# Four pieces of a fused graph network kernel on one core: count blocks turned beside the attention edges, projections inside the hops, scaled one-hots, clearing among the fetches

### What is the reference?

```python
# L2, called twice: conv(x, W1, b1), prelu, then conv(h, W2, b2) + x, prelu
xt = x @ W
m = segment_sum(xt[src], dst) * Binv[:, None]
out = segment_sum(m[dst], src) * Dinv[:, None] + b
# L3
src = node_in[edge_src]; s0 = src[:, :64]; s1 = src[:, 64:].reshape(-1, 64, 3)
a0 = edge_attr[:, 0:1]; a1 = edge_attr[:, 1:4]
out0 = alpha * (einsum('ei,io->eo', s0 * a0, w_00_0) + inv_sqrt3 * einsum('eim,em,io->eo', s1, a1, w_11_0))
out1 = alpha * (einsum('ei,io,em->eom', s0, w_01_1, a1) + einsum('eim,io->eom', s1 * a0[:, :, None], w_10_1))
messages = concat(out0, out1) * msg_rad(edge_len_emb)
agg = segment_sum(messages, edge_dst) / 4
```

### What was edited?

- The clearing pieces 6 to 25 are issued among the fetches of the sorted edges, one after every fifth group, and without a wait for the piece before. The fetch registers are loaded for four groups at once.
- The blocks of AT are turned, copied and stored to AM in the loop over L1's edges, 6.25 blocks a group, in banks 0 and 1, which that loop uses for turning one-hots.
- The steps of h0's first part are issued among a0's projections. Those of a1 and l3 are issued within h1, h2 and h3, as soon as a part of five windows is done, in banks 5 to 7.
- In L3 the one-hot is scaled by the four coefficients (three on ScalarE, one on VectorE), and TensorE multiplies the rows as gathered by four scaled one-hots, where there were three matmuls with one one-hot. The ring of gathers has five places in place of three.

```diff
-GATHERS = {"k0": 5, "k1": 5, "l1": 6, "l3": 3}
+GATHERS = {"k0": 5, "k1": 5, "l1": 6, "l3": 5}
...
-        rt = [GP.alloc_register(f"e0_pool{j}") for j in range(4)]
+        rt = [GP.alloc_register(f"e0_pool{j}") for j in range(16)]
         with GP.If_eq(in_order, 0):
             for i in range(G):
-                GP.reg_load(rt, e0.bitcast(I)[0:1, 4 * i:4 * i + 4])
+                if i % 4 == 0:
+                    GP.reg_load(rt, e0.bitcast(I)[0:1, 4 * i:4 * i + 16])
                 for j in range(4):
                     if fetch_mine("pool", i, j):
-                        first = GP.snap(rt[j], min_val=0, max_val=R2 - 128)
+                        first = GP.snap(rt[4 * (i % 4) + j], min_val=0, max_val=R2 - 128)
                         GP.dma_start(PA[:, 4 * i + j, :], SW[bass.ds(first, 128), :]).then_inc(fetched[2 + i % 2].sem, 16)
+                if i % 5 == 4:
+                    clear([5 + i // 5])
         GP.end_ifs()
-        clear(range(5, PIECES))
+        with GP.If_ne(in_order, 0):
+            clear(range(5, PIECES))
+        GP.end_ifs()
         GP.dma_start(every[NODES:TABLE].rearrange("(p c) -> p c", p=128),
                      zero[:, 0:(TABLE - NODES) // 128]).then_inc(table_clear.sem, 16)
 
@@ -797,10 +817,9 @@
         for k in range(4):
             GP.wait_ge(*y_out[k](len(range(k, W, 4))))
...
+        for k in range(4):
+            SY.wait_ge(*counted[k](KG - (k == 3)))
+        for n in range(4 * W + 2):
+            if n < 4 * W:
+                if n >= 4:
+                    SY.wait_ge(*block_turned("l1", 2 * (n - 4) + 2))
+                u, first, _ = blocks(2 * n)
+                nb = 7 if n % 4 == 0 else 6
+                SY.dma_start(COUNTS[:, n % 4, 0:128 * nb],
+                             AT[128 * u:128 * (u + 1), 128 * first:128 * (first + nb)]).then_inc(left_in[n % 4].sem, 16)
+            if n >= 2:
+                for f in (2 * n - 4, 2 * n - 3):
+                    u, first, nb = blocks(f)
+                    SY.wait_ge(*block_copied("l1", f + 1))
+                    SY.dma_start(AM[128 * first:128 * (first + nb), 128 * u:128 * (u + 1)].rearrange("(b p) s -> p b s", p=128),
+                                 AMT[:, f % 4, 0:nb, :]).then_inc(am_out[f % 4].sem, 16)
+
...
@@ -2105,9 +2133,29 @@
...
+
+        def turn_blocks(f):
+
+            n, nb = f // 2, blocks(f)[2]
+            P.wait_ge(*left_in[n % 4](n // 4 + 1))
+            if f % 2:
+                P.wait_ge(*onehot_t("l1", n + 2))
+            elif f:
+                P.wait_ge(*block_copied("l1", f))
+            else:
+                P.wait_ge(*onehot_t("l1", 1))
+            for k in range(nb):
+                c = 128 * (4 * (f % 2) + k)
+                mm = P.transpose(bank[(n + f % 2) % 2][:, 128 * k:128 * (k + 1)], COUNTS[:, n % 4, c:c + 128], ident)
+            mm.then_inc(block_turned.sem, 1)
+
         for it in range(G + 4):
             if it + 1 < G:
+                if it >= 1:
+                    P.wait_ge(*block_copied("l1", min(2 * it - 1, 8 * W)))
                 turn_onehot("l1", it + 1, OH8[:, (it + 1) % 8, :], ident)
+            if it < 4 * W:
+                turn_blocks(2 * it)
...
+            if it < 4 * W:
+                turn_blocks(2 * it + 1)
...
+        def copy_blocks(f):
+            _, _, nb = blocks(f)
+            S.wait_ge(*block_turned("l1", f + 1))
+            if f >= 4:
+                S.wait_ge(*am_out[f % 4](f // 4))
+            S.activation(AMT[:, f % 4, 0:nb, :], bank[(f // 2 + f % 2) % 2][:, 0:128 * nb].rearrange("p (b s) -> p b s", s=128),
+                         ACT.Copy).then_inc(block_copied.sem, 1)
+
         for it in range(G + 4):
             if it + 1 < G:
                 copy_onehot("l1", it + 1)
+            if it < 4 * W:
+                copy_blocks(2 * it)
             i = it - 1
...
+            if it < 4 * W:
+                copy_blocks(2 * it + 1)
...
+        S.activation(XS[:, w, :], bank[6 + w % 2][:, 0:256], ACT.Copy).then_inc(taken.sem, 1)
+
+    def blocks(f):
+
+        q, second = f // 2 % 4, f % 2
+        first = (0, 7, 13, 19)[q]
+        return f // 8, first + 4 * second, (3 if q == 0 else 2) if second else 4
...
-        for r in range(2):
-            name = f"a{r}"
-            for w in range(W + 1):
-                if w < W:
-                    P.wait_ge(*ready(name, w + 1))
-                    if w >= 2:
-                        P.wait_ge(*copied(name, w - 1))
-                    turn(name, w, (HX if r else H)[:, w, :], bank[w % 2])
-                if w >= 1:
-                    u = w - 1
-                    P.wait_ge(*copied(name, u + 1))
-                    if u >= 2:
-                        P.wait_ge(*taken(name, u - 1))
-                    proj(XT[:, u % 2, :], WB if r else WA, 256, bank[2 + u % 2]).then_inc(projected.sem, 1)
-            P.wait_ge(*taken(name, W))
-            for h in (2 * r, 2 * r + 1):
-                hop(h)
-
-
...
+        P.wait_ge(*block_copied("l1", 8 * W))
...
+        for w in range(W + 2):
             if w < W:
-                P.wait_ge(*ready("l3", w + 1))
-                if w >= 2:
-                    P.wait_ge(*copied("l3", w - 1))
-                for k in range(4):
-                    src = H[:, w, 0:64] if k == 0 else H[:, w, 64:256].rearrange("p (i m) -> p m i", m=3)[:, k - 1]
-                    mm = P.transpose(bank[w % 2][0:64, k * 128:(k + 1) * 128], src, ident)
-                mm.then_inc(turned.sem, 1)
-            if w >= 1:
-                u = w - 1
-                P.wait_ge(*copied("l3", u + 1))
-                if u >= 2:
-                    P.wait_ge(*y_copied("l3", u - 1))
-                for k in range(4):
-                    mm = P.matmul(bank[2 + u % 2][:, k * 128:(k + 1) * 128], XT3[0:64, u % 2, k * 128:(k + 1) * 128],
-                                  (W0 if k == 0 else W1c)[0:64, :], start=True, stop=True)
-                mm.then_inc(projected.sem, 1)
+                turn_a(0, w)
+            if 1 <= w <= W:
+                project_a(0, w - 1)
+            if w >= 2:
+                P.wait_ge(*taken("a0", w - 1))
+                hop_products(0, 0, w - 2)
+        for h in range(4):
+            if h:
+                P.wait_ge(*hop_out(HOPS[h - 1], W))
+            for part in range(1 if h == 0 else 0, 5):
+                for u in range(W):
+
+                    k, step = divmod(u - 6, 3)
+                    if 0 <= k < 5 and step < 2:
+                        if h == 1 and part:
+                            (turn_a, project_a)[step](1, 5 * part - 5 + k)
+                        elif h == 2 and part == 0:
+                            (turn_a, project_a)[step](1, 20 + k)
+                        elif h == 3 and part:
+                            if step == 0 and part == 1 and k == 0:
+                                P.wait_ge(*w11_scaled("l3", 1))
+                            (turn_l3, project_l3)[step](5 * part - 5 + k)
+                    if h == 2 and part == 0:
+                        P.wait_ge(*taken("a1", u + 1))
+                    hop_products(h, part, u)
+
+
+        for w in range(20, W + 1):
+            if w < W:
+                turn_l3(w)
+            if w > 20:
+                project_l3(w - 1)
+        P.wait_ge(*hop_out("h3", W))
...
+        def turn_a(r, w):
+            P.wait_ge(*ready(f"a{r}", w + 1))
+            if w >= 1:
+                P.wait_ge(*copied(f"a{r}", w))
+            turn(f"a{r}", w, (HX if r else H)[:, w, :], bank[5])
+
+        def project_a(r, w):
+            P.wait_ge(*copied(f"a{r}", w + 1))
+            if w >= 2:
+                P.wait_ge(*taken(f"a{r}", w - 1))
+            proj(XT[:, w % 2, :], WB if r else WA, 256, bank[6 + w % 2]).then_inc(projected.sem, 1)
...
+                    if w % 5 == 4:
+                        V.wait_ge(*hop_out(name, w + 1))
+                        end2(w // 5, h // 2)
...
+                S.activation(YB[:, u % 4, :], bank[6 + u % 2][:, :], ACT.Copy).then_inc(y_copied.sem, 1)
+                S.wait_ge(*y_copied("l3", u + 1))
+                S.dma_start(YT[u * 128:(u + 1) * 128, :], YB[:, u % 4, :]).then_inc(y_out[u % 4].sem, 16)
...
         for i in range(G):
-            if i >= 3:
-                GP.wait_ge(*weighed("l3", i - 2))
-                GP.wait_ge(*weights_in("l3", i - 2))
-            gather("l3", i, YT, 512, isrc, o_q)
+            if i >= 5:
+                GP.wait_ge(*summed("l3", i - 4))
+            gather("l3", i, YT, 512, isrc, o_w + 256)
...
+            S.wait_ge(*onehot("l3", i + 1))
+            if i >= 4:
+                S.wait_ge(*summed("l3", i - 3))
             for k in range(4):
-                S.activation(MSG[:, j, k, :].rearrange("p (m o) -> p m o", m=4), r_[:, k, :, 0, :], ACT.Copy,
-                             scale=cc[:, k, 0:1])
-            for k in (2, 3):
-                for m_ in range(3):
```

(176 more changed lines are left out.)

80 lines of the change are left out of this document (16 added, 64 removed).

### What does the profiler show before the change?

One profiled execution on the slowest core, in us unless ns is written; L12 is line 12 of the kernel. 1 busy time (PEld: TensorE's weight loads), 2 busy tenths in 40 slices (PEclk: granted clock), 3 DMA queues, 4 the chain that ended last, 5 costly groups with the idle time before them and its releaser, 6 DMA issues.

```text
span 5576.6 us, 67903 instructions
## 1 busy us (share of the span) xinstructions
PE 4109.8 (74%) x18955; PEld 3095.6 (56%) x18955; DVE 3043.7 (55%) x6566; ACT 1575.2 (28%) x4698; POOL 3739.9 (67%) x3065
## 2 busy tenths in 40 slices
PE   4446663666975665599696767699999999887775
PEld 3323332444653333366465444478888888767774
DVE  6567777886166665788514888720001000168887
ACT  1112222662222222477221111133201000045553
POOL 4267778888866777888885777787788300037774
PEclk9765666998996566699895888899999999969998
DMA  5689995663238999476421111279965555446665
GB/s 146 218 283 302 303 301 110 161 163 47 1 57 275 309 311 285 100 169 145 70 1 25 30 30 30 37 165 244 213 154 115 153 151 153 123 136 193 195 189 142
DMA packets 677926, 869.44 MB, mean 156 GB/s; under 512 B 273077, under 2 KB 482020, under 8 KB 677432
## 3 DMA queue, kind: packets, MB, share of 16 engines
q0 software_dynamic: 297488, 385.75, 30.2%
q1 hardware_dynamic: 290098, 429.36, 25.6%
q10 hardware_dynamic: 89974, 49.94, 3.0%
HBM read 645.18 MB, written 219.58 MB: 155 GB/s over the span
## 4 chain that ended last, share of the span: by engine, by line
PE 34%; POOL 20%; issue 15%; DVE 13%; DMA 13%; ACT 4%; DVEq 1%; POOLq 1%; SPq 0%; ACTq 0%
POOL arena L739 20%; PE bank L2147 19%; DVE arena L1142 5%; DMA VE<-arena 4%; DMA arena<-KVT,arena 4%; PE bank L2067 3%; PE bank L1878 3%; PE bank L2077 3%; DMA arena<-YT,arena 2%; DMA ATT<-arena 2%; PE bank L2160 1%; DVE arena L1271 1%; ACT arena L1804 1%; PE bank L2202 1%; ACT arena L1808 1%
## 5 line engine op out<-in xcount | busy, mean ns | idle before, releaser
L2147 PE MATMUL bank<-arena 128*128 128x256 f32 x5000 | 1103.5, 380 | 7.8 <-DMA arena<-AM 6.3
L739 POOL DMA_INDIRECT arena<-KVT,arena x832 | 822.4, 988 | 310.5 <-issue 240.3
L2147 PEld LDWEIGHTS bank<-arena 128*128 128x128 f32 x5000 | 941.9, 190 | 132.5 <-issue 6.5
L739 POOL DMA_INDIRECT arena<-YT,arena x416 | 444.4, 1068 | 698.2 <-DMA YT<-arena 571.8
L792 POOL DMA_INDIRECT arena<-ATTR,arena x416 | 655.1, 1575 | 150.8 <-issue 150.8
L762 POOL DMA_INDIRECT sc<-arena x391 | 654.2, 1673 | 126.0 <-issue 114.2
L776 POOL DMA_INDIRECT ATT<-arena x391 | 651.7, 1667 | 127.0 <-issue 114.3
L1974 PE MATMUL bank<-arena 128*128 128x273 f32 x1664 | 456.8, 412 | 167.9 <-DVE arena L1271 117.9
L739 POOL DMA_INDIRECT arena<-X1T,arena x416 | 406.4, 977 | 172.6 <-issue 125.9
L2011 PE MATMUL bank<-arena 128*128 x832 | 319.3, 384 | 247.2 <-ACT arena L1660 199.8
L1224 DVE TENSOR_TENSOR arena<-arena,bank 128x256 f32<-128x256 f32 x832 | 293.9, 416 | 349.9 <-DMA arena<-KVT,arena 347.2
(11 more groups left out here) (306 smaller groups left out, 7151.1 us busy)
## 6 DMA issues: line engine op xcount, KB each, us to landing
VE<-arena SPq DMA_DIRECT2D x208, 512.0 KB, 5.3
arena<-VE SPq DMA_DIRECT2D x208, 512.0 KB, 3.6
arena<-ATT SPq DMA_DIRECT2D x250, 320.0 KB, 3.3
arena<-AM SPq DMA_DIRECT2D x250, 320.0 KB, 2.9
ATT<-arena POOLq DMA_DIRECT2D x25, 1600.0 KB, 5.8
AM<-arena ACTq DMA_DIRECT2D x125, 192.0 KB, 3.9
AM<-arena ACTq DMA_DIRECT2D x125, 128.0 KB
arena<-KVT,arena POOLq DMA_INDIRECT x832
```

The lines of the kernel that those rows point to most:

```text
L739: GP.indirect_dma_start(out=ring[:, i % n, k, :], out_offset=None, in_=table, in_offset=bass.IndirectOffsetOnAxis(ap=idx[:, 4 * i + k:4 * ...
L2147: mm = P.matmul(bank[j][:, 0:256], left[:, 128 * j:128 * (j + 1)], right[:, u, :], start=(u == 0), stop=(u == W - 1))
```

### How long did it take before?

| | us |
|---|---|
| median of three runs | 5588.27 (5570.69 to 5596.99) |
| the profiled execution: its own time, its span | 5577.76, 5576.6 |
| busy: TensorE matmul, its weight loads | 4109.8 (74%), 3095.6 (56%) |
| busy: GpSimd, VectorE, ScalarE | 3739.9 (67%), 3043.7 (55%), 1575.2 (28%) |
| chain that ended last: TensorE, GpSimd, issue, VectorE, DMA | 34%, 20%, 15%, 13%, 13% of the span |

### What happened to the run time?

Run time went down by 3.6%.

The changed kernel takes 5384.55 us (median) where the kernel before takes 5586.02 us: a ratio of 0.9639, with a 95% interval from 0.961 to 0.9668. That is 3.6% faster. The profiled execution took 5384.78 us, with a span of 5383.6 us. One of the four executions of the changed kernel took 12513.02 us; it is left out of the ratio, and no trace shows why it was slow.

What follows compares the result with a forecast made beforehand. It took TensorE to bound the hops, VectorE's norms a0, and gathers L1's and L3's edges. Terms of -74 - 40 - 10 - 43 - 40 + 25 - 15 = -197 us gave 5390 us, 5305 to 5475 in 8 of 10 cases.

Steps and rivals of the forecast that it cites:

- seven terms: Stage-by-stage changes summed by the prediction: -74 - 40 - 10 - 43 - 40 + 25 - 15 = -197 us.
- turning the 625 count blocks: In hop h0, bound by TensorE: turning costs 74 us there and leaves h0, a gain of 74 us.
- The charge of 25 us on L1's edges: L1's edges, bound by gathers: blocks add 106 us of TensorE and couple it to ScalarE, charged 25 us.
- The two shared banks: L1's loop, strongest way to the other side: ring of turned blocks and one-hots waits in a circle, adding 156 us.
- Issuing h0's first part among the projections ahead of it (a0): In a0, paced by VectorE's norms: the first fifth of h0, 54 us, fills its waits, perhaps 40 us net.
- Clearing the table of counts among the fetches of the edges: At the start: VectorE's 51 us wait goes, but the pieces delay the fetches on shared DMA engines; gain 40 us.
- The projections before h2 (a1), moved into h1: In h1: the 36 us of a1 come down to their matmuls, a gain of about 10 us.
- L3's projections, moved into h3: Of 98 us, about 30 stay as matmuls in h3 and 25 as a tail, a gain of 43 us.
- L3's edges: The stage took 580 us; VectorE's work falls but gathers at over 5 us a group remain; gain 15 us.
- The added matmul passes: In L3's edges: TensorE gets eight passes a tile for six, weighed within the stage's gain of 15 us.

### Why was the prediction right?

The forecast of 5390 us met 5384.55, and its main mechanisms held. That it met within 6 us is luck: five of its seven terms were off by 8 to 25 us, some too high and some too low, and the misses cancelled.

The main cause is that turning the 625 count blocks left hop h0, the first of L2's four products, which TensorE bounds, and went to a stage that GpSimd's gathers bound, the loop over L1's edges. With that part alone in the kernel before, the time fell from 5588.1 to 5507.1 us: 81 of the 201 us of the whole change, the largest part. Turning cost h0 75 us (345 us against 270 for a plain hop; 74 were forecast).

**The charge of 25 us on L1's edges, for the blocks' time on TensorE and for two banks shared with ScalarE, was the mis-sized term: it measured 0.** GpSimd takes 532 us from the first to the last of L1's 416 gathers, 1.28 us each, before and after the change. TensorE waited 167.5 us for VectorE's sums in that stage before, and 100.2 us after. With every block turned twice the gathers still took 534.9 us and the kernel 5392.2. The two shared banks made no circle either: TensorE's waits for ScalarE's copies there come to 25 us in the changed kernel, the longest 3.3 us. TensorE's busy time rose by 47 us for 107 us of block records, because its other records became shorter: the granted clock, a mean of the two levels 1.2 and 2.4 GHz, rose from 0.83 to 0.91 as TensorE idled less, and to 0.94 with the blocks turned twice. This is the direction of the Trainium skill's "TensorE: Matmul & The Clock Gate", Part 1, where the clock follows the engine's activity; the trace agrees. No run held the clock at 0.83; by an estimate from these rows TensorE would then have been busy for about 511 us (393.8, and 107.2 x 0.91 / 0.83) of the stage's 581, so there would have been room even so.

**Issuing h0's first part among the projections ahead of it (a0) was put at 40 us of its 54 and gave 22 to 24.** The step that failed was the size of the idle time to be filled. TensorE works without a break only from 22 us after L1's sums on, when VectorE has normed the first windows. From there a0 took 52 us by itself, and TensorE's own turning and projecting, 1.08 us a window, fills 27 of them; about 25 are left. With both there, TensorE works 3.2 us a window without a gap and becomes the limit itself. With that part put back behind a0 the kernel took 5409.4 us and the stretch 344.5 us in place of 320.3.

**Clearing the table of counts among the fetches of the edges was put at 40 us and gave 27 to 32.** VectorE's wait of 51.2 us for the end of the clearing went. But the fetches issued by SyncE ended 16.5 us later (258.7 us for 242.2) with the pieces beside them, and VectorE got its edges 14.0 us later (260.2 us for 246.2). Then it waited 5.9 us for a scan on TensorE and ScalarE which the wait for the clearing had covered before. So its next step came 31.3 us earlier (277.1 us for 308.4), which is 51.2 less 14.0 less 5.9, and L1's first gather 31.8 us earlier. The prediction had foreseen the contention and taken 11 us off for it; the wait behind it wasn't in its sum. With the clearing moved alone the kernel before took 5552.4 us in place of 5580.7. The Trainium skill says in "DMA: Bandwidth & Descriptors", "Issuing engines are not separate DMA queues", that queues of different engines share the same DMA engines; the later fetches agree with it.

**The projections before h2 (a1), moved into h1, were forecast at 10 us and gave 9.2. L3's projections, moved into h3, were put at 43 us and gave 30:** h3 grew by 34 us where 30 were counted, the tail after it takes 30 us where 25 were, and the stretch that the two replace was 94 us, not 98.

**L3's edges were put at 15 us and gave 26, 23 of them between the first and the last gather, for a reason that the prediction didn't have.** It was right that gathers bound the stage. But a gather instruction itself became shorter, 1013 ns for 1068, because VectorE runs fewer operations that read two SBUF tensors, two a group of edges in place of three. With two such products a group put back, to no other purpose, the gathers took 1064 ns and the kernel 5413.4 us; with reductions of the same length that read one tensor they took 1004 ns and 5390.6 us. The added matmul passes, which the prediction weighed, didn't matter: GpSimd went on gathering without a pause, and TensorE waited 51.9 us for gathered rows. The deeper ring of gathers had no part in it between the first and the last gather, since GpSimd's idle time between them is the same in both kernels (126.4 and 126.5 us); it was not tried by itself.

### What carries over to other kernels?

Move work out of a stage that its engine bounds into one that another engine paces, and price it there by the pacing engine's gaps, not by the moved work's own time: 107 us of matmul records cost nothing beside gathers, while filling idle time with the products of the next hop gave half the forecast where it made TensorE the new limit. A wait that is taken away can uncover a shorter one behind it, here 5.9 us behind 51.2. When two stages are merged, add up the work of the engine that does both before taking their overlap as won. Where GpSimd's gathers set the pace, look at what VectorE reads meanwhile, even if VectorE is half idle.

### What did the runs show of the hardware?

A VectorE operation that reads two SBUF tensors can hold up a gather instruction of GpSimd that starts under it. In the kernel before, the median gather of L3 took 946 ns, and 155 of the 416 took over 1000. One of them in the timeline, with the VectorE operations beside it (start, length; the lines of other engines are left out):

```profile
5295.29 0.95 DVE L1566 TENSOR_TENSOR arena<-arena 128x768 f32<-128x768 f32 x1
5295.40 1.66 POOL L739 DMA_INDIRECT arena<-YT,arena  x1 [0.30 <-issue]
5296.16 0.55 DVE L1568 TENSOR_TENSOR arena<-arena 128x384 f32<-128x384 f32 x1
5296.63 1.03 DVE L1572 TENSOR_REDUCE arena<-arena 128x256 f32<-128x768 f32 x1
5297.36 0.95 POOL L739 DMA_INDIRECT arena<-YT,arena  x1 [0.30 <-issue]
```

The gather begins just after the first product has begun, and it ends 0.82 us after that product does; the second product and the reduction run beside it and don't hold it up. Of the 166 gathers of that kernel's L3 that start under such a product, 155 go the same way to within 0.01 us: each takes what is left of the product at its start plus 0.82 us (0.21 us left, 1.03 us; 0.44 left, 1.26; 0.84 left, 1.66). Four start when less than 0.14 us is left, and take 0.95 us like an undisturbed gather.

VectorE is hardly held up in return. The other seven gathers start within 0.04 us of the product's own start; they take 0.94 us, and the product takes 0.05 to 0.07 us longer (1.02 us in place of 0.96 for 128x768). Products that start later beside a running gather take no longer than others.

The Trainium skill has this in "SBUF — State Buffer", "SBUF: two separate sides": VectorE and GpSimd share a pair of ports, which goes for a whole instruction to whichever starts first, a VectorE operation with two SBUF inputs, among others, or the GpSimd operation, if that reads SBUF. The gather does, for its indices. The runs agree for gathers that start second; where the gather is first, the product loses 0.07 us at most here, not the length of the gather. They also show the size: 51 ns on the mean gather for two products a group, 21 us over 416 gathers, and nothing for reductions of one input.
